# Value products of the attended sums on two row tiles, one token half each, into two banks

**Profiler page.** One profiled execution on the slowest core, in us unless ns is written; L12 is line 12 of the kernel. 1 busy time (PEld: TensorE's weight loads), 2 busy tenths in 40 slices (PEclk: granted clock), 3 DMA queues, 4 the chain that ended last, 5 costly groups with the idle time before them and its releaser, 6 DMA issues.

```text
span 953.4 us, 22406 instructions
## 1 busy us (share of the span) xinstructions
PE 904.9 (95%) x7066; PEld 586.3 (61%) x7066; DVE 741.8 (78%) x2085; ACT 506.9 (53%) x1217; POOL 414.9 (44%) x482
## 2 busy tenths in 40 slices
PE   1389999999999999999999999999999999999997
PEld 1266656666666666666666666666766666656543
DVE  0368778888888888888888888888988888888573
ACT  0046656565555655555566555555665555555432
POOL 2246644455444544554445435544454445443220
PEclk9979999999999999999999999999999999999999
DMA  2111033333223333332233333322333332102243
GB/s 29 17 17 16 7 64 62 72 71 71 46 44 72 72 64 70 72 70 50 41 71 72 64 71 71 71 56 44 63 72 67 69 71 67 53 23 63 65 111 85
DMA packets 159886, 56.08 MB, mean 59 GB/s; under 512 B 121627, under 2 KB 159772, under 8 KB 159772
## 3 DMA queue, kind: packets, MB, share of 16 engines
q1 hardware_dynamic: 157064, 54.37, 28.6%
q10 hardware_dynamic: 2708, 0.28, 0.2%
HBM read 47.27 MB, written 7.31 MB: 57 GB/s over the span
## 4 chain that ended last, share of the span: by engine, by line
PE 86%; DVE 2%; DMA 1%; issue 0%; POOL 0%; ACT 0%; SPq 0%; DVEq 0%; ACTq 0%
PE work L1176 15%; PE work L1150 14%; PE work L1192 14%; PE work L1210 7%; PE work L1137 7%; PE work L1161 6%; PE work L1246 3%; PE work L1289 2%; PE work L1307 2%; PE work L1202 2%; PE work L1267 2%; PE work L1219 2%; PE work L1331 2%; PE work L1228 1%; PE work L1255 1%; PE work L1296 1%
## 5 line engine op out<-in xcount | busy, mean ns | idle before, releaser
L1814 ACT ACTIVATE probs<-work 128x408 f32<-128x408 f32 (+1 forms) x448 | 208.0, 511 | 128.8 <-PE work L1150 127.2
L2449 DVE TENSOR_REDUCE row_max<-work 128x1 f32<-128x408 f32 (+1 forms) x448 | 241.2, 574 | 13.5 <-PE work L1161 12.6
L1176 PE MATMUL work<-probs,keys 128*64 128x408 f32 x896 | 177.3, 509 | 0.0
L1192 PE MATMUL work<-act,w 128*64 128x408 f32 x768 | 158.8, 515 | 0.8 <-DVE scaled L2472 0.7
L932 POOL TENSOR_TENSOR mean<-total,one_of_d 102x8 f32<-102x8 f32 x64 | 13.2, 206 | 291.4 <-DVE total L2337 291.3
L944 POOL TENSOR_TENSOR rstd<-var,minus_half 102x8 f32<-102x8 f32 x64 | 104.8, 1638 | 50.5 <-DVE var L2346 50.4
L2472 DVE SCALAR_TENSOR_TENSOR scaled<-work,minus_b,spread 128x408 f32<-128x408 f32 x192 | 119.4, 638 | 7.0 <-PE work L1192 3.7
L1176 PEld LDWEIGHTS work<-probs,keys 128*64 128x64 f32 x896 | 62.6, 137 | 84.2 <-issue 77.7
L1827 ACT ACTIVATE act<-work 128x408 f32<-128x408 f32 x192 | 95.1, 519 | 28.0 <-PE work L1192 13.5
L2344 DVE TENSOR_REDUCE squares<-sq 102x8 f32<-102x512 f32 x64 | 43.5, 680 | 72.0 <-POOL sq L937 71.9
L1161 PE MATMUL work<-x_hi,query_hi 64*128 64x408 f32 x448 | 95.9, 398 | 3.0 <-ACT query_exact L1915 2.2
(11 more groups left out here) (154 smaller groups left out, 1653.6 us busy)
## 6 DMA issues: line engine op xcount, KB each, us to landing
spread<-share_rows SPq DMA_DIRECT2D x128, 306.0 KB, 5.4
pixels<-in_x SPq DMA_DIRECT2D x882, 7.0 KB
out<-result SPq DMA_DIRECT2D x32, 196.0 KB
share_rows<-exact_t SPq DMA_DIRECT2D x32, 19.1 KB, 1.4
h<-in_txt SPq DMA_DIRECT2D x32, 8.0 KB
out<-result SPq DMA_DIRECT2D x32, 8.0 KB
pixels<-in_x ACTq DMA_DIRECT2D x14, 7.0 KB
w<-in_L_ffn_expert_w SPq DMA_DIRECT2D x4, 48.0 KB
```

The source lines that it names most:

```text
L1176: mm = pe.matmul(bank[h * D:(h + 1) * D, 0:HALF], keys[:, S.ring1(stage), t, :], probs[:, S.prob(stage, t), h * HALF:(h + 1) * HALF], star ...
L1192: mm = pe.matmul(bank[rows, 0:HALF], w2[:, chunk(c)[1], rows], act1[:, c % 4, :], start=True, stop=True)
L1814: act.activation(probs[0:n, S.prob("B", t), h * HALF:(h + 1) * HALF], take_from(u)[0:n, 0:HALF], ACT.Exp, scale=SCALE).then_inc(drained[u. ...
L2449: dve.tensor_reduce(row_max[0:n, t, h:h + 1], work[u.bank][0:n, 0:HALF], AX.X, ALU.max).then_inc(drained[u.bank], 1)
```

**Starting point.**

| | before |
|---|---|
| median of 3 runs | 957.56 us |
| the profiled execution | 955.17 us |
| its span | 953.4 us |
| TensorE (PE) busy | 904.9 us, 95% |
| TensorE weight loads (PEld) busy | 586.3 us, 61% |
| VectorE (DVE) busy | 741.8 us, 78% |
| ScalarE (ACT) busy | 506.9 us, 53% |
| GpSimd (POOL) busy | 414.9 us, 44% |
| granted clock of TensorE, mean | 0.992 |

**Computes.**

```python
h = jnp.concatenate([patches(x) @ W.T + b, txt], axis=1)          # 32 x 816 x 64
n = layernorm(h)
Q, K, V = n @ Wq + bq, n @ Wk + bk, n @ Wv + bv
h = h + softmax(Q @ K.T / 8) @ V
n = layernorm(h)
share = softmax(top_2(softmax(relu(n @ r_w1 + r_b1) @ r_w2 + r_b2)))
h = h + sum over the two chosen experts of share * (relu(relu(n @ w1 + b1) @ w2 + b2) @ w3 + b3)
```

**Patch.**

`attn` makes its product from 64 rows and 65 columns of `value_w` for each half and group, 8 products where there were 4, each half into a bank of its own; `attn_rows` writes the halves to their places in `attn`. The calls of several steps are in another order on all engines, and some products take other banks; of the steady step the diff shows the calls of TensorE that moved.

```diff
-            def attn(S, i):
+            def attn(S):
+
                 if S.runs("P"):
                     wait_read(pe, last_use(S, "blend"))
-                    n = 2 * (D + 1)
-                    bank = take(S, "attn", i)
-                    for t in range(2):
-                        c = (2 * i + t) * ROWS
-                        mm = pe.matmul(bank[0:ROWS, t * n:(t + 1) * n], blend_t[:, c:c + ROWS],
-                                       value_w[:, :], start=True, stop=True)
-                    mm.then_inc(filled, 1)
+                    banks = [take(S, "attn", h) for h in range(2)]
+                    n = D + 1
+                    for t in range(TT):
+                        for h, rows in enumerate(HALVES):
+                            mm = pe.matmul(banks[h][0:ROWS, t * n:(t + 1) * n], blend_t[rows, t * ROWS:(t + 1) * ROWS],
+                                           value_w[rows, h * n:(h + 1) * n], start=True, stop=True)
+                    mm.then_inc(filled, 2)
...
             def steady(S):
                 attend(S, "P", 3)
                 attend(S, "P", 4)
-                attend(S, "P", 5)
                 expert_out(S, "R", 4)
                 expert_out(S, "R", 5)
+                attend(S, "P", 5)
                 attend(S, "P", 6)
                 scores(S, 0)
                 scores_t(S, 0)
                 scores(S, 1)
-                attn(S, 0)
-                attn(S, 1)
+                attn(S)
                 router(S)
                 patches_turned(S)
                 scores_t(S, 1)
...
                 scores_t(S, 2)
+                scores(S, 4)
                 hidden1(S, "F", 1)
-                scores(S, 4)
                 hidden2(S, 0)
...
                 hidden2(S, 3)
-                attend(S, "B", 0)
                 hidden2(S, 4)
                 expert_bias(S)
+                attend(S, "B", 0)
+                attend(S, "B", 1)
                 expert_out(S, "F", 0)
                 expert_out(S, "F", 1)
                 hidden2(S, 5)
-                attend(S, "B", 1)
                 max_over_features(S)
...
                         dve.tensor_tensor(
-                            groups(attn[:, i * TT * D:(i + 1) * TT * D]),
+                            attn[:, :].rearrange("p (t h d) -> p t h d", h=2, d=D)[:, :, i, :],
                             src[:, :, 0:D], inv_sum[:, i, :].unsqueeze(2).broadcast_to([ROWS, TT, D]),
                             ALU.mult).then_inc(drained[u.bank], 1)
```

More of the change, by code:

```diff
@@ L77 @@
     ("T", ("logits",), 5),
-    ("B", ("scores_t", 2, 0), 1),
-    ("B", ("scores_t", 2, 1), 0),
+    ("B", ("scores_t", 2, 0), 0),
+    ("B", ("scores_t", 2, 1), 1),
+    ("A", ("scores", 4, 0), 3),
+    ("A", ("scores", 4, 1), 4),
     ("F", ("hidden1", 2), 6),
     ("F", ("hidden1", 3), 2),
-    ("A", ("scores", 4, 0), 3),
-    ("A", ("scores", 4, 1), 4),
     ("F", ("hidden2", 0), 5),
@@ L101 @@
     ("E", ("norm1", 1), 5),
-    ("X", ("embed",), 6),
+    ("X", ("embed",), 0),
     ("B", ("scores_t", 6, 0), 1),
     ("B", ("scores_t", 6, 1), 3),
-    ("T", ("hidden1", 0), 0),
+    ("T", ("hidden1", 0), 6),
     ("T", ("hidden1", 1), 7),
@@ L109 @@
     ("F", ("hidden2", 3), 1),
-    ("B", ("blend",), 4),
     ("F", ("hidden2", 4), 3),
     ("F", ("moe",), 2),
-    ("F", ("hidden2", 5), 5),
+    ("B", ("blend",), 4),
+    ("F", ("hidden2", 5), 0),
     ("A", ("shift",), 1),
-    ("P", ("norm2",), 0),
+    ("P", ("norm2",), 3),
     ("T", ("weights",), 6),
@@ L123 @@
     (
-        ("X", ("patches",), 0),
-        ("E", ("norm1", 0), 1),
+        ("X", ("patches",), 2),
+        ("E", ("norm1", 0), 0),
         ("E", ("norm1", 1), 4),
         ("X", ("embed",), 5),
-        ("E", ("query", 0), 4),
+        ("E", ("query", 0), 0),
         ("E", ("query", 1), 1),
@@ L131 @@
     (
-        ("A", ("scores", 0, 0), 1),
+        ("A", ("keys", 0), 4),
+        ("A", ("keys", 1), 6),
+        ("A", ("scores", 0, 0), 5),
         ("A", ("scores", 0, 1), 7),
@@ L135 @@
         ("A", ("scores", 1, 1), 3),
-        ("X", ("patches",), 6),
         ("A", ("scores", 2, 0), 7),
-        ("A", ("scores", 2, 1), 5),
-        ("A", ("keys", 0), 6),
-        ("A", ("keys", 1), 3),
+        ("A", ("scores", 2, 1), 1),
+        ("X", ("patches",), 2),
         ("A", ("scores", 3, 0), 7),
-        ("A", ("scores", 3, 1), 2),
+        ("A", ("scores", 3, 1), 5),
         ("A", ("scores", 4, 0), 0),
         ("A", ("scores", 4, 1), 3),
-        ("A", ("scores", 5, 0), 6),
+        ("A", ("scores", 5, 0), 1),
         ("A", ("scores", 5, 1), 4),
-        ("A", ("scores", 6, 0), 0),
+        ("A", ("scores", 6, 0), 6),
         ("A", ("scores", 6, 1), 5),
-        ("X", ("embed",), 7),
+        ("X", ("embed",), 2),
         ("E", ("norm1", 0), 3),
@@ L169 @@
         ("B", ("scores_t", 2, 1), 7),
-        ("A", ("scores", 2, 0), 3),
-        ("A", ("scores", 2, 1), 4),
+        ("A", ("scores", 2, 0), 4),
+        ("A", ("scores", 2, 1), 3),
         ("B", ("scores_t", 3, 0), 1),
@@ L181 @@
         ("B", ("scores_t", 4, 0), 4),
-        ("B", ("scores_t", 4, 1), 0),
-        ("E", ("norm1", 0), 2),
+        ("B", ("scores_t", 4, 1), 2),
+        ("E", ("norm1", 0), 0),
         ("E", ("norm1", 1), 7),
@@ L197 @@
         ("A", ("scores", 0, 0), 6),
-        ("A", ("scores", 0, 1), 0),
+        ("A", ("scores", 0, 1), 7),
         ("A", ("scores", 1, 0), 0),
-        ("A", ("scores", 1, 1), 7),
+        ("A", ("scores", 1, 1), 1),
         ("B", ("scores_t", 0, 0), 4),
@@ L239 @@
     (
-        ("T", ("router",), 4),
-        ("A", ("scores", 0, 0), 1),
+        ("T", ("router",), 1),
+        ("A", ("scores", 0, 0), 4),
         ("A", ("scores", 0, 1), 7),
@@ L245 @@
         ("P", ("attn", 1), 7),
-        ("A", ("scores", 1, 0), 6),
-        ("A", ("scores", 1, 1), 3),
+        ("A", ("scores", 1, 0), 3),
+        ("A", ("scores", 1, 1), 6),
         ("B", ("scores_t", 0, 0), 2),
@@ L293 @@
         ("F", ("hidden2", 0), 2),
-        ("T", ("logits",), 4),
-        ("P", ("attn", 0), 3),
+        ("T", ("logits",), 3),
+        ("P", ("attn", 0), 5),
         ("P", ("attn", 1), 1),
-        ("F", ("hidden2", 1), 4),
         ("A", ("scores", 0, 0), 6),
         ("A", ("scores", 0, 1), 7),
-        ("X", ("patches",), 2),
         ("A", ("scores", 1, 0), 3),
         ("A", ("scores", 1, 1), 0),
+        ("F", ("hidden2", 1), 4),
+        ("X", ("patches",), 2),
         ("B", ("scores_t", 1, 0), 1),
@@ L406 @@
     (
-        ("A", ("scores", 0, 0), 0),
-        ("A", ("scores", 0, 1), 5),
+        ("A", ("scores", 0, 0), 2),
+        ("A", ("scores", 0, 1), 1),
         ("A", ("scores", 1, 0), 7),
         ("A", ("scores", 1, 1), 4),
-        ("T", ("router",), 2),
+        ("T", ("router",), 0),
         ("T", ("logits",), 0),
         ("A", ("scores", 2, 0), 1),
-        ("A", ("scores", 2, 1), 5),
+        ("A", ("scores", 2, 1), 2),
         ("F", ("hidden1", 2), 7),
         ("F", ("hidden1", 3), 4),
-        ("A", ("keys", 0), 2),
+        ("A", ("keys", 0), 5),
         ("A", ("keys", 1), 6),
@@ L428 @@
         ("F", ("hidden2", 1), 7),
+        ("B", ("scores_t", 2, 0), 5),
+        ("B", ("scores_t", 2, 1), 4),
         ("A", ("scores", 4, 0), 6),
         ("A", ("scores", 4, 1), 0),
-        ("B", ("scores_t", 2, 0), 5),
-        ("B", ("scores_t", 2, 1), 4),
         ("F", ("hidden1", 4), 3),
@@ L469 @@
         ("F", ("hidden2", 0), 2),
-        ("F", ("hidden2", 1), 4),
-        ("F", ("hidden2", 2), 3),
-        ("R", ("back",), 5),
+        ("F", ("hidden2", 1), 7),
+        ("F", ("hidden2", 2), 4),
+        ("R", ("back",), 1),
         ("B", ("scores_t", 1, 0), 7),
@@ L498 @@
         ("T", ("router",), 7),
-        ("T", ("logits",), 5),
-        ("P", ("attn", 0), 4),
-        ("P", ("attn", 1), 3),
+        ("T", ("logits",), 2),
+        ("P", ("attn", 0), 5),
+        ("P", ("attn", 1), 1),
         ("F", ("hidden2", 0), 2),
-        ("F", ("hidden1", 2), 3),
+        ("F", ("hidden1", 2), 0),
         ("F", ("hidden1", 3), 5),
@@ L506 @@
         ("F", ("hidden1", 4), 7),
-        ("F", ("hidden1", 5), 0),
+        ("F", ("hidden1", 5), 3),
         ("F", ("moe",), 5),
         ("F", ("hidden2", 2), 7),
-        ("F", ("hidden2", 3), 2),
+        ("F", ("hidden2", 3), 6),
         ("R", ("back",), 1),
-        ("F", ("hidden2", 4), 4),
+        ("F", ("hidden2", 4), 2),
         ("F", ("hidden2", 5), 3),
@@ L515 @@
         ("T", ("hidden1", 1), 7),
-        ("T", ("weights",), 2),
+        ("T", ("weights",), 1),
         ("P", ("norm2",), 6),
@@ L522 @@
         ("F", ("hidden1", 3), 5),
-        ("R", ("back",), 1),
+        ("R", ("back",), 4),
         ("T", ("logits",), 7),
+        ("F", ("moe",), 6),
         ("F", ("hidden2", 0), 0),
-        ("F", ("moe",), 6),
         ("F", ("hidden2", 1), 2),
@@ L538 @@
     (
-        ("F", ("moe",), 0),
-        ("F", ("hidden2", 0), 4),
-        ("F", ("hidden1", 2), 6),
+        ("F", ("hidden1", 2), 0),
```

(126 more changed lines are left out.)

61 lines of the change are left out of this document (26 added, 35 removed).

**Forecast.** TensorE, busy for 95% of the span, was taken as the bound; 0.89 - 0.69 = 0.20 us an image, 32 times, gives 6.4 us, less perhaps a microsecond of waits: 951.5 us, between 946.0 and 957.0.

**After the run.** Change in run time: -0.48%.

| | before | after |
|---|---|---|
| median of 11 runs | 957.55 us | 951.91 us |
| lowest to highest | 955.53 to 958.02 us | 951.41 to 955.69 us |
| the profiled execution | 955.17 us | 951.72 us |
| its span | 953.4 us | 949.9 us |
| granted clock of TensorE, mean | 0.992 | 0.998 |

The ratio of after to before is 0.9952, with a 95% interval from 0.9941 to 0.9963: the kernel is 3.5 to 5.6 us faster. The medians differ by 5.6 us, the means of the 11 runs by 4.6, the two profiled executions by 3.5.

A forecast was written before the change was run, and what follows sets the result against it.

The forecast's parts named there:

- The saving of 0.20 us a step: Value products on TensorE: 16 matmuls of 65 columns take 0.69 us where 8 of 130 took 0.89, per image.
- the change of shape: TensorE going from 64-row to 128-row products: about 0.17 us, not saved, moved between the value products and the router.
- What sets the pace: Value products on TensorE: weight loads, 0.043 us for each 102 columns, scaled from the keys' 0.054; 0.69 us for 16.
- That all of it reaches the end: TensorE's saving comes off the end for each of 32 images, 6.4 us, if no other engine becomes late.
- a microsecond set aside for waits: New waits at full buffers may eat a microsecond or so of the saving.
- The way to the other side: Value products' halves might not overlap in float32: 1.38 us, 0.49 more an image, 973 us; slower by over 0.2%: 0.09.

**Why the prediction came out as it did.**

The forecast was 951.5 us, between 946 and 957, and 951.91 us was measured, a ratio of 0.9952 (0.9941 to 0.9963). Total and direction were right. Two of the steps behind them were not, and one price was off where it cancels. That the total came within 0.4 us is luck in part: the steady steps, where the gain was to be made, account for 4 us of it, the two profiled executions differ by 3.5 and the means of the runs by 4.6, and the two profiles don't show where the rest of the medians' 5.6 us lies.

**The main cause.** The value products take less time on TensorE, which works through the steady steps nearly without a pause. With the products on two row tiles (a row tile is the 64 of TensorE's 128 rows that a product with 64 rows uses), the stretch from the last score products ahead of them to the router's first shrank from 0.280 + 0.887 to 0.185 + 0.784 us, by 0.20 us, and the step from 27.154 to 26.994 us. With the products changed alone, in the old order and the old banks, the step took 27.009 us and the kernel 3.2 us less than before; with the new order and banks and the old products the step took 27.151 us, that of before, and the whole kernel was 0.9991 (0.9982 to 1.0001) of the time before. So the order and the banks, most of the diff's lines, brought nothing in the steady steps by themselves, and 0.015 us a step on top of the new products.

**The saving of 0.20 us a step** was forecast as 0.89 - 0.69, and the change of shape, 64 rows to 128, was said to move from ahead of the value products to behind them without getting cheaper. That held: 16 matmuls take 0.69 us in the chain of waits, the gap ahead fell by 0.095 us, and one of about 0.09 us is now behind them. This agrees with what the Trainium skill states in "TensorEngine Tiling (Array Packing)", section Key Properties: another tiling mode means that TensorE is drained, another tile of the same mode does not. The price of the change of shape was put at 0.17 us from the chain of waits; by starts it is the 0.095. The forecast's sum doesn't use it, since it goes away ahead of the products and comes up again behind them.

**What sets the pace** was sized right and explained wrongly. The forecast took the 0.054 us a matmul of the keys' products (128 weight columns, also on two tiles) for the price of one load, which gives 0.043 us for 102 columns, as if each load had its turn alone. In fact a load of 102 columns holds its row tile for about 0.090 us, and two tiles load at once: pairs start 0.090 us apart, the two of a pair within 0.015 us. The division of the keys' pace by two hid this, since 2 x 0.043 and 0.090 give nearly the same sum. Where it matters, the difference is large: with all products of one half ahead of those of the other the matmuls on a tile kept their 0.090 us, the products took 1.19 us to the router, the step 27.370 us and the kernel 962.35 us, more than before the change. With 66 weight columns instead of 102 (36 of the 102 tokens of each group left out) and the same 65 moving ones the pairs came 0.060 us apart. The Trainium skill states in "TensorE: Matmul & The Clock Gate", section LDWEIGHTS (loading the stationary operand), that the time of a load follows from its columns alone, in nanoseconds columns / 1.2; the estimate by it is 0.085 us for 102 columns and 0.055 for 66, and the traces' 0.090 and 0.060 are 0.005 above both.

**That all of it reaches the end** is the step that failed. The forecast took TensorE as the only bound, since it was busy for 95% of the span and VectorE for 78%, multiplied by 32 images and got 6.4 us, with a microsecond set aside for waits. The step gained 0.160 us of the 0.20, and only the steady ones gained: from the fourth image's value products to the 28th's the lead grew by 3.95 us; from the first to the fourth it didn't grow, and behind the 28th hardly (0.07 us to the last image's, before it shrank at the end). Of the missing 0.04 us about 0.02 lie in the router's three products, which now stand behind the change of shape: from their first start to the next product it is 0.661 us, and was 0.646. About 0.03 is a wait for VectorE, and 0.01 comes back elsewhere. In the changed kernel (start, duration, count, idle time and what ended it):

```profile
530.13 2.05 DVE L2442 TENSOR_REDUCE row_max<-work 128x1 f32<-128x408 f32 x4
...
539.80 1.06 DVE L2442 TENSOR_REDUCE row_max<-work 128x1 f32<-128x408 f32 x2
```

```profile
540.92 0.19 PEld L1150 LDWEIGHTS work<-shifted_hi,x_hi 64*128 64x128 f32 x2 [0.21 <-DVE row_max L2442]
```

The same load in the kernel before:

```profile
543.76 0.21 PEld L1150 LDWEIGHTS work<-shifted_hi,x_hi 64*128 64x128 f32 x2 [0.18 <-DVE row_max L2449]
```

From the first row maximum of a step to the last of score tile 5 (there are 7 tiles, 0 to 6) VectorE works for 10.7 us without a pause, beside the value products, and TensorE needs the bank that this last one frees; the weights behind it are loaded 0.06 us after it ends. This wait was there before the change (0.20 us between two groups of matmuls that are otherwise 0.185 apart) and has grown to 0.24; VectorE had no pause in that stretch before either, 532.86 to 543.71 us. How near VectorE is was shown by the value products with 66 weight columns: TensorE saved another 0.21 us a step, and the step stayed at 26.992 us. There too VectorE worked without a pause for 10.7 us, and TensorE lost the 0.21 us where it takes banks that VectorE had just read.

**The way to the other side**, that the two parts of a float32 product would keep the halves from overlapping, 973 us, did not come true: it priced each of the 16 matmuls at 0.086 us. The measured 0.090 is near that, but it is paid once for two matmuls on two tiles, 8 times and not 16.

**What to carry to other kernels.**

Products that use 64 of 128 rows, or a block-diagonal weight, can be split over two row tiles, but the calls must alternate between the tiles: the same 16 matmuls took 0.78 us to the next product in turns and 1.19 us one half after the other. Count the weight columns of such small products and not only the moving ones: with 65 moving columns, 102 weight columns gave a pace of 0.090 us a pair and 66 gave 0.060. And before a saving is multiplied by the steps, look for the longest stretch without idle time on the next engine and for the bank that its end frees: a share of 78% over the span did not show that VectorE would hold the step once TensorE needed less than 0.2 us more.

**What the runs showed of the hardware beyond that.**

A small float32 matmul pair with 66 weight columns takes 0.060 us for both tiles together, 0.030 us a matmul; so there is no floor of 0.043 us for each matmul, though the biases' products, with 64 weight and 102 moving columns, run at nearly that pace in both kernels, 0.70 us for 16.

Kernels with the same calls on TensorE up to their first value product reached it at different times. The six with the filling steps of the change started it at 84.71, 84.54, 85.68, 85.86, 85.82 and 85.77 us; with the old filling steps, and only the products changed, it was 86.92 us instead of 85.15. Of the six, the four later ones have TensorE at 1.2 GHz for 17.1 us of the stretch from 50 to 72 us, the two early ones for 3.4 us; the one at 86.92 us shows no 1.2 GHz there. So a longer time at the lower clock goes with a later start, but doesn't explain all of these differences. The end varies too: from the first value matmul of the last image to the end it is 44.8 us before and 45.7 after, but 44.5 with 66 weight columns and 44.8 with one half after the other, on the same calls. Differences of a microsecond between single profiles say nothing here. The median length of a step is steadier: 27.154 us before and 27.151 with the old products in the new order, 26.994 after and 26.992 with 66 weight columns.
